# Two self-attention layers on eight cores: the first layer's split products replaced by plain single precision on array halves

### What does this kernel compute?

```python
# layer 0
q, k, v = conv1x1(x, Wq, bq), conv1x1(x, Wk, bk), conv1x1(x, Wv, bv)      # (b, 64, 4096)
energy = einsum('bcn,bcm->bnm', q, k)
att = softmax(energy.reshape(b, hw * hw), axis=-1).reshape(b, hw, hw)
x = gamma * conv1x1(einsum('bcm,bmn->bcn', v, att), Wo, bo) + x
# layer 1
q, k, v = ...                                                            # (b, 32 | 32 | 256, 4096)
attention = softmax(einsum('bdi,bdj->bij', q, k), axis=-1)
x = gamma * einsum('bcj,bij->bci', v, attention) + x
```

### What was edited?

In the first layer q, k, v and the exponentials stay plain float32. q and k are held in both halves of the partitions (for q, even tiles in the lower half and odd tiles in the upper); a block's two energy matmuls read 64 partitions each, the lower and the upper. A block's two attention matmuls read all 128 partitions and write 64 partitions each, the lower and the upper half of one PSUM bank; the output projection adds the two halves, as it did before with v's two parts. No exponentials are rounded or split. TensorE takes two blocks' energies and then two blocks' attention. The ring has 27 places, none of them in x, which is loaded once; energies run 24 blocks ahead. The diff, cut to its core:

```diff
-AHEAD = RING - 2
-E_AHEAD = AHEAD + 2
+E_AHEAD = RING - 3
@@ first layer, TensorE
             def energy0(i):
                 for j in range(2):
                     t = 2 * u + j
-                    for k0 in (ks, k0lo):
-                        last = mm(dst[:, j, :], qs[:, t * P:(t + 1) * P], k0[:, cols(n)],
-                                  start=k0 is ks, stop=k0 is k0lo)
+                    half = slice(j * D0, (j + 1) * D0)
+                    last = mm(dst[:, j, :], q0[half, t * P:(t + 1) * P], k0[half, cols(n)], start=True, stop=True)
             def attend0(i):
-                pe.wait_ge(*lo_done(i))
+                pe.wait_ge(s0_exp, i + 1)
                 for j in range(2):
-                    for part in (phi, plo):
-                        last = mm(ps[:, n % 2, :], v0[:, 2 * u + j, :],
-                                  part[:, i % SLOTS, j * BANK:(j + 1) * BANK],
-                                  start=u == 0 and j == 0 and part is phi,
-                                  stop=u == U0 - 1 and j == 1 and part is plo)
+                    last = mm(ps[j * D0:(j + 1) * D0, n % 2, :], v0[:, 2 * u + j, :],
+                              ring(i)[:, j * BANK:(j + 1) * BANK], start=u == 0, stop=u == U0 - 1)
-            for i in range(BLOCKS):
-                if i + AHEAD < BLOCKS and (i + AHEAD) % U0 == U0 - 1:
-                    turn_max((i + AHEAD) // U0)
-                if i + E_AHEAD < BLOCKS:
-                    energy0(i + E_AHEAD)
+            for i in range(0, BLOCKS, 2):
+                for ahead in (i + E_AHEAD, i + 1 + E_AHEAD):
+                    if ahead < BLOCKS:
+                        energy0(ahead)
+                turned = i + E_AHEAD - TURN_MAX_BEHIND
+                if turned < BLOCKS and turned % U0 == U0 - 2:
+                    turn_max(turned // U0)
...
                 attend0(i)
+                attend0(i + 1)
@@ ScalarE: q in both halves, no rounding of exponentials
-            def round0(i):
-                act.wait_ge(s0_exp, i + 1)
-                if i >= SLOTS:
-                    act.wait_ge(s0_av, i - SLOTS + 1)
-                nc.scalar.copy(phi[:, i % SLOTS, :], ring(i)).then_inc(hi_act, 1)
@@ GpSimd
-            for i in range(BLOCKS):
-                if hi_on(i) == ON_POOL:
...
-                if lo_on_pool(i):
-                    pool.wait_ge(*lo_done(i - 1))
-                    pool.wait_ge(*hi_done(i))
-                    nc.gpsimd.tensor_tensor(plo[:, i % SLOTS, :], ring(i), phi[:, i % SLOTS, :].bitcast(F32),
-                                            ALU.subtract).then_inc(lo_pool, 1)
@@ VectorE
-            def low0(n):
-                dve.wait_ge(p0_hi, n + 1)
-                low(qs[D0:P, cols(n)], ps[0:D0, bank, :], pc[0:D0, BQK0:BQK0 + 1], qs[0:D0, cols(n)])
-                for half in (0, D0):
-                    last = low(k0lo[half:half + D0, cols(n)], ps[D0:P, bank, :], pc[D0:P, BQK0:BQK0 + 1],
-                               ks[D0:P, cols(n)])
+            def keys0(n):
+                dve.wait_ge(p0_qk, n + 1)
                 for half in (0, D0):
+                    last = nc.vector.tensor_scalar(k0[half:half + D0, cols(n)], ps[D0:P, qk_bank(n), :],
+                                                   pc[D0:P, BQK0:BQK0 + 1], None, ALU.add)
...
-                if not lo_on_pool(i):
-                    dve.wait_ge(*hi_done(i))
-                    nc.vector.tensor_tensor(plo[:, i % SLOTS, :], ring(i), phi[:, i % SLOTS, :].bitcast(F32),
-                                            ALU.subtract).then_inc(lo_dve, 1)
@@ SyncE
-            for n in range(NC):
-                sp.wait_ge(*lo_done(last_block((IN_X, n))))
-                sp.dma_start(xs[:, n, :, :], x[:, n, :, :]).then_inc(x_again[n], 16)
```

More of the change, by code:

```diff
@@ L49 @@
 SLOTS = 4
-IN_VALUES, IN_X, IN_PROB, IN_WEIGHTS = range(4)
+IN_VALUES, IN_LOW, IN_HALF, IN_PROB, IN_WEIGHTS = range(5)
 VALUES_PLACES = 8
-PLACES = ([(IN_VALUES, 0), (IN_VALUES, 1)] + [(IN_X, n) for n in range(NC)] + [(IN_PROB, s) for s in range(SLOTS)]
-          + [(IN_VALUES, s) for s in range(2, VALUES_PLACES)] + [(IN_WEIGHTS, 0)])
+LOW_PLACES = 6
+HALVES_PLACES = 2 * XBUF
+PLACES = ([(IN_VALUES, s) for s in range(VALUES_PLACES)] + [(IN_LOW, s) for s in range(LOW_PLACES)]
+          + [(IN_HALF, s) for s in range(6)] + [(IN_PROB, s) for s in range(SLOTS)]
+          + [(IN_HALF, s) for s in range(6, HALVES_PLACES)] + [(IN_WEIGHTS, 0)])
 RING = len(PLACES)
-AHEAD = RING - 2
-E_AHEAD = AHEAD + 2
+E_AHEAD = RING - 3
 EBUF = 3
@@ L72 @@
 MOVE_AT = 4
-SHARES_AT = BLOCKS - AHEAD + 6
+SHARES_AT = BLOCKS - 12
+TURN_MAX_BEHIND = 2
 FOLD_AT = 2 * P
-WO_AT = {BLOCKS - 18: 0, BLOCKS - 13: 3, BLOCKS - 12: 4, BLOCKS - 8: 5, BLOCKS - 6: 6, BLOCKS - 4: 1, BLOCKS - 2: 2}
+WO_AT = {BLOCKS - 18: 0, BLOCKS - 14: 3, BLOCKS - 12: 4, BLOCKS - 8: 5, BLOCKS - 6: 6, BLOCKS - 4: 1, BLOCKS - 2: 2}
 WO_ORDER = list(WO_AT.values()) + [NC - 1]
@@ L83 @@
 X1_ON_POOL = [4, 5, 6]
-ON_ACT, ON_POOL, ON_DVE = range(3)
-LAST = BLOCKS - AHEAD
 LOWS_AT = {NC - 3: 1}
@@ L97, in v1_bank @@
     return 2 if n % 2 else 6
[L101 to L114, removed]
+QK_HI, QK_LO, VALUES, TURN, ENERGY, KEYS = range(6)
 def values_on_pool(n):
@@ L130, in order_of_projections @@
         if n < NC:
-            steps.append((LOW, n))
+            steps.append((KEYS, n))
         if n >= 1:
@@ L215, in build @@
         xs = sb("xs", [P, NC, CT, BANK], F32)
+        with nc.sbuf_tensor("q0s", [P, N], F32) as q0:
+            pass
         qs = sb("qs", [P, N], F32R)
+        with nc.sbuf_tensor("k0s", [P, N], F32) as k0:
+            pass
         ks = sb("ks", [P, N], F32R)
         prob = sb("prob", [P, SLOTS, WIDE], F32)
+        with nc.sbuf_tensor("ring_halves", [P, HALVES_PLACES, WIDE], F32) as ring_halves:
+            pass
         phi = sb("phi", [P, SLOTS, WIDE], F32R)
@@ L254, in build @@
         ident_r = sb("ident_r", [P, P], F32R)
+        ident_2 = sb("ident_2", [P, D0], F32R)
         gbo = sb("gbo", [P, CT], F32)
@@ L283, in build @@
         z_dram = nc.dram_tensor("z_dram", (QC, P, TPC), F32, kind="Internal").ap()
+        with nc.sbuf_tensor("v0s", [P, 2 * N], F32) as v0s:
+            pass
         v_low = sb("v_low", [P, NT * C], F32R)
-        v0 = v_low[:, 0:NT * 2 * D0].rearrange("p (t m) -> p t m", t=NT)
-        k0lo = v_low[:, N:2 * N]
+        v0 = v0s[:, 0:NT * D0].rearrange("p (t m) -> p t m", t=NT)
+        ring_low = v0s[:, NT * D0:2 * N].rearrange("p (s n) -> p s n", s=LOW_PLACES)
         with nc.sbuf_tensor("ring_values", [P, VALUES_PLACES, WIDE], F32) as ring_values:
@@ L309, in ring @@
                 return ring_values[:, index, :]
-            if kind == IN_X:
-                return xs[:, index, :, :].rearrange("p k n -> p (k n)")
+            if kind == IN_LOW:
+                return ring_low[:, index, :]
+            if kind == IN_HALF:
+                return ring_halves[:, (index % 2) * XBUF + index // 2, :]
             return prob[:, index, :] if kind == IN_PROB else ring_weights[:, :]
@@ L324, in build @@
         x_loaded = [sem(f"x_loaded{n}") for n in range(NC)]
-        x_again = [sem(f"x_again{n}") for n in range(NC)]
         w0_loaded = sem("w0_loaded")
@@ L335, in build @@
         ident_rounded = sem("ident_rounded")
+        ident_halved = sem("ident_halved")
         consts_set = sem("consts_set")
@@ L342, in build @@
         p0_qk = sem("p0_qk")
-        p0_hi = sem("p0_hi")
-        p0_lo = sem("p0_lo")
+        p0_q = sem("p0_q")
+        p0_k = sem("p0_k")
         p0_v = sem("p0_v")
@@ L355, in build @@
         s0_exp = sem("s0_exp")
[L356 to L360, removed]
         s0_av = sem("s0_av")
@@ L420, in build @@
         y_ready = sem("y_ready")
[L422 to L430, removed]
         def xlo0_done(n):
@@ L448, in cols, with tiles_of @@
             return slice(n * BANK, (n + 1) * BANK)
+        def tiles_of(a, j):
+            return a.rearrange("p (u j m) -> p u j m", j=2, m=P)[:, :, j, :]
         def settled(engine):
@@ L525, in project0 @@
                     if n >= 2:
-                        pe.wait_ge(p0_lo, n - 1)
+                        pe.wait_ge(p0_q, n - 1)
+                        pe.wait_ge(p0_k, n - 1)
                     product(ps[:, qk_bank(n), :], w0_hi, xhi, WQK0, True, False)
@@ L546, in project0 @@
                     if n == 0:
-                        pe.wait_ge(ident_rounded, 1)
+                        pe.wait_ge(ident_halved, 1)
                     if 1 <= n < NC - 1:
@@ L551, in project0 @@
                     for t in range(TPC):
-                        last = mm(ps[:, turn_bank(n), t * P:(t + 1) * P], vstack[:, n % 2, t * P:(t + 1) * P],
-                                  ident_r[:], start=True, stop=True)
+                        last = mm(ps[:, turn_bank(n), t * D0:(t + 1) * D0], vstack[:, n % 2, t * P:(t + 1) * P],
+                                  ident_2[:], start=True, stop=True)
                     last.then_inc(p0_turned, 1)
```

(96 more changed lines are left out.)

### Where does the old version spend its time?

How to read it: one execution, slowest core, us unless ns; L and a number is a source line. 1 busy time by engine, 2 the same in 40 slices (tenths; PEclk the granted TensorE clock), 3 DMA queues, 4 the chain that set the end, 5 groups by cost and what they waited for, 6 DMA issues and landing times.

```text
span 611.3 us, 7121 instructions; the slowest of 8 cores (608.4 to 611.3 us)
## 1 busy us (share of the span) xinstructions
PE 575.9 (94%) x2510; PEld 450.5 (74%) x2510; DVE 497.7 (81%) x627; ACT 490.0 (80%) x666; POOL 276.2 (45%) x125
## 2 busy tenths in 40 slices
PE   4998999999999999998998989999999999998996
PEld 2776777777777777775557977778788878886885
DVE  3798899999999999999988779886766778765334
ACT  4985999999999999999969636556788868885662
POOL 0863365665656665653329715965466500000000
PEclk9999899999999999999999999999999999999998
DMA  8200000000000000005300000000010002002000
GB/s 233 98 2 0 1 1 0 3 0 0 1 0 2 0 1 0 2 0 171 106 1 1 1 1 0 1 1 1 2 17 0 2 0 53 34 19 52 2 0 35
DMA packets 5494, 12.89 MB, mean 21 GB/s; under 512 B 1362, under 2 KB 1618, under 8 KB 5458
## 3 DMA queue, kind: packets, MB, share of 16 engines
q1 hardware_dynamic: 5458, 12.43, 7.1%
HBM read 10.29 MB, written 2.11 MB: 20 GB/s over the span
## 4 chain that ended last, share of the span: by engine, by line
PE 51%; ACT 22%; DVE 13%; issue 9%; POOL 2%; DMA 1%; SPq 0%; DVEq 0%
PE ps L763 28%; ACT phi L921 10%; ACT ring_values L913 5%; PE ps L750 5%; ACT xs L913 4%; PE ps L662 4%; PE ps L569 4%; PE ps L519 3%; DVE ring_values L1193 3%; PE ps L588 3%; PE ps L715 2%; ACT prob L913 2%; DVE plo L1265 2%; DMA xs<-x_in 1%; DVE xs L1193 1%
## 5 line engine op out<-in xcount | busy, mean ns | idle before, releaser
L588 PE MATMUL ps<-phi,v_low 128*128 128x512 f32 x256 | 107.3, 419 | 10.3 <-POOL plo L1113 6.7
L1386 DVE TENSOR_TENSOR plo<-prob,phi 128x1024 fp32r<-128x1024 f32 x64 | 90.0, 1406 | 32.5 <-ACT prob L1042 32.5
L1033 ACT ACTIVATE phi<-ps 128x1024 fp32r<-128x1024 f32 x64 | 65.6, 1025 | 62.1 <-PE ps L750 61.8
L569 PE MATMUL ps<-ks,qs 128*128 128x512 f32 x256 | 103.1, 403 | 1.0 <-DVE v_low L1167 0.8
L588 PE MATMUL ps<-plo,v_low 128*128 128x512 f32 x256 | 101.5, 396 | 0.0
L569 PE MATMUL ps<-v_low,qs 128*128 128x512 f32 x256 | 101.0, 394 | 0.0
L1153 POOL TENSOR_TENSOR att<-att,prob 128x1024 f32<-128x1024 f32 x30 | 74.0, 2467 | 39.7 <-DVE plo L1386 39.4
L1303 DVE TENSOR_REDUCE unit_neg<-ps 128x1 f32<-128x1024 f32 x48 | 58.7, 1223 | 37.6 <-PE ps L662 37.3
L588 PEld LDWEIGHTS ps<-phi,v_low 128*128 128x128 f32 x256 | 48.4, 189 | 35.3 <-POOL plo L1113 16.6
L763 PE MATMUL ps<-phi,v_low 128*128 128x512 f32 x256 | 69.5, 396 | 4.1 <-DVE att L1448 1.9
L763 PE MATMUL ps<-phi,v_high 128*128 128x512 f32 x256 | 69.8, 396 | 0.0
(11 more groups left out here) (149 smaller groups left out, 1156.0 us busy)
## 6 DMA issues: line engine op xcount, KB each, us to landing
xs<-x_in SPq DMA_DIRECT2D x16, 512.0 KB, 5.6
y_out<-xs SPq DMA_DIRECT2D x8, 256.0 KB, 2.2
att<-z_dram SPq DMA_DIRECT2D x4, 256.0 KB, 4.7
att<-w_parts SPq DMA_DIRECT2D x1, 384.0 KB, 12.7
att<-w_parts SPq DMA_DIRECT2D x1, 256.0 KB, 4.7
wo0s<-w_o SPq DMA_DIRECT2D x1, 128.0 KB, 12.4
ident<-identity SPq DMA_DIRECT2D x1, 64.0 KB, 8.4
z_dram<-rzg SPq DMA_DIRECT2D x4, 2.0 KB, 2.5
```

The costliest lines, as they stand in the source:

```text
L569: last = mm(dst[:, j, :], qs[:, t * P:(t + 1) * P], k0[:, cols(n)], start=k0 is ks, stop=k0 is k0lo)
L588: last = mm(ps[:, n % 2, :], v0[:, 2 * u + j, :], part[:, i % SLOTS, j * BANK:(j + 1) * BANK], start=u == 0 and j == 0 and part is phi, st ...
L1033: nc.scalar.activation(phi[:, u % SLOTS, :].rearrange("p (k n) -> p k n", k=2), banks, ACT.Exp).then_inc(s1_hi, 1)
L1386: nc.vector.tensor_tensor(plo[:, u % SLOTS, :], prob[:, u % SLOTS, :], phi[:, u % SLOTS, :].bitcast(F32), ALU.subtract).then_inc(s1_lo, 1)
```

### How long did it take before?

| | before |
|---|---|
| time, median of 3 runs | 613.26 us (612.29 to 623.01) |
| span of the profiled execution, slowest core | 611.3 us (cores 608.4 to 611.3) |
| PE busy | 575.9 us, 94%, 2510 matmul records |
| PE weight loads | 450.5 us, 74% |
| DVE busy | 497.7 us, 81% |
| ACT busy | 490.0 us, 80% |
| POOL busy | 276.2 us, 45% |
| mean granted TensorE clock, the profiled core | 0.995 |
| DMA traffic | 12.89 MB |

### Faster or slower?

Run time went down by 1.6%.

The changed kernel takes 603.07 us (602.27 to 603.08); the kernel before, beside it, 612.29 to 613.26 us. The ratio is 0.984, 95% interval 0.982 to 0.986: 1.6% faster, some 10 us.

The account below looks back on a forecast made before the run. It took PE to set the pace after the change, at 2.31 us a block against 1.95. 613 + 37 (mixed blocks) + 5 (attention-only end) - 10 (first stage) is about 645; it predicted 643 us, range 592 to 665.

Parts of the forecast that it names:

- two limits close together, TensorE at 1.86 us and ACT: First layer's steady part before: eight fp32r matmuls take 1.86 us; ACT has an exp and, seven blocks in eight, a copy.
- DVE and ACT fall to 1.3 and 1.2 us a block and TensorE sets the pace: First layer after the change: rounding copies go, leaving DVE about 1.3 us and ACT about 1.2 a block; PE paces.
- A plain matmul is two records of 0.43 us: First-layer products: a single-precision matmul costs 0.86 us; four a block cost 3.44 us in series, 1.72 with both halves busy.
- Four matmuls take five slots of 0.43 us: First-layer groups on array halves: records start in order, so the halves overlap incompletely and a group takes 2.15 us.
- A change between row and column halves costs about 0.16 us: Between energies and attention in the first layer: the array runs empty at each change, estimated at the 0.16 us tail.
- The lighter first stage, with q and k no longer split, gives back perhaps 10 us: First stage, before attention: without splitting q and k it gives back perhaps 10 us.
- The end of the first layer, where only attention is left, adds about 5 us: Attention-only end of the first layer, with the projections in between: adds about 5 us.
- +37 us over the 104 blocks that have both energies and attention: First-layer blocks with both kinds of work: 2.31 us a block against 1.95, adding 37 us in all.
- The strongest way to the other side: First layer: halves fill each other's gaps, 1.88 us a block, about 598 us; faster by over 2% given 0.33.

### Why was the prediction wrong?

The prediction said 643 us, 592 to 665, and slower; the kernel takes 603.07 us, 1.6% less than before. The main cause of the measured gain is that the exponentials' rounding is gone. It had paced the first layer through ACT (1.14 us for an exp and 7/8 of a 0.94 us copy, 1.96 us a block); now TensorE paces it at 1.89 us. With the rounding left out of the kernel before and the old matmuls kept it took 594.46 us, and with ACT's copy put back into the changed kernel, where no matmul reads it or waits for it, 610.90 us. TensorE's new form did not win anything, but it had been forecast to cost 0.36 us a block more than the old pace, and it does not.

**What bounds the kernel before: two limits close together, TensorE at 1.86 us and ACT.** Right, and ACT was the one that bound. The prediction added nothing up for it. From start to start of ACT's instructions it comes to 1.96 us a block, and 1.99 with the copy of 0.48 us that moves the attention out once in 16 blocks; between the first attention and the last energies a block took 2.00 us on the slowest core. The prediction's 1.95 us divided all matmul records of a stretch by eight, the few small ones between the blocks among them. DVE stood close behind, busy for 58.4 of 60 us.

**DVE and ACT fall to 1.3 and 1.2 us a block and TensorE sets the pace.** Right: the profile after has PE busy 60.00 of 60 us and in 89% of the chain that ended last, DVE 38.4 and ACT 36.3 of 60, 1.2 and 1.1 us a block.

**A plain matmul is two records of 0.43 us.** Right: weights load at steps of 0.43 us, and with the energies' overlap taken away (both matmuls of a block on one half of the rows) the energies of two blocks took 1.71 us more, 0.86 a block.

**Four matmuls take five slots of 0.43 us, because the second half's first record begins only with the second record of the first half.** This is the step that failed. They take four slots: a group of four lasts 1.92 us (energies) or 1.86 us (attention), the change between row and column halves included, where 2.31 was forecast. The forecast took all starts to be in one queue. With the order of the energies changed so that the upper half's matmuls stand behind both of the lower half's, the group still took 1.93 us and the kernel 604.35 us; strict order of records would have given about 670 us by the estimate made before that run. The two row halves work off their own matmuls side by side. The Trainium skill, in TensorE: Matmul & The Clock Gate, "The mechanism", says that matmuls on different row groups overlap and also that matmuls start and end strictly in program order. The overlap agrees with this trace; for the order across halves the run of 604.35 us says otherwise, and the measurement decides.

**A change between row and column halves costs about 0.16 us.** Right: the round trip costs 0.34 us, 0.17 each way on average (0.20 with the energies, 0.14 with the attention). With TensorE changing after every block, after two and after four, 0.35, 0.34 and 0.34 us were left over 1.72 us a block, and the kernels took 620.68, 603.07 and 593.24 us. The Trainium skill's TensorEngine Tiling (Array Packing), "Key Properties", has it that a change of tiling mode drains the engine. The trace agrees: each change costs time, 0.17 us on average.

**The lighter first stage, with q and k no longer split, gives back perhaps 10 us.** Wrong: it gave nothing. TensorE was busy throughout in both kernels, as the stretch from 20 to 50 us shows (us, then PE, PEld, DVE, ACT and POOL busy with records; before, then after):

```profile
20.00:50.00 30.00, 29.92 (x138) 23.67 (x137) 27.50 (x41) 25.35 (x39) 20.85 (x13) 1.00 0.01 3
20.00:50.00 30.00, 30.00 (x137) 18.43 (x135) 22.52 (x35) 17.94 (x32) 20.18 (x14) 1.00 0.03 10
```

So removing ACT's and DVE's splits frees nothing there. The last projection of that stage starts at 51.8 us before and at 51.9 after. The first attention matmul even comes later, at 69.9 instead of 65.6 us, since the energies of 26 blocks lie ahead of it and not of 22.

**The end of the first layer, where only attention is left, adds about 5 us.** It added nothing: from the last energies to the last attention matmul went 37.7 us before and 37.8 after, although four more blocks' attention lie there now. Before, the rounding had held TensorE back there too; without it the same stretch took 33.0 us.

**+37 us over the 104 blocks that have both energies and attention.** With the measured 1.89 us against 1.96 it is -0.07 x 104 = -7 us. By the profiled executions: the start costs 4.3 us; from the first attention to the last energies the time shrinks from 212.0 us for 106 blocks to 195.0 us for 102, -17.0, of which four blocks fewer make about 8 and the pace, 2.00 us against 1.91 with all that lies between, the other 9; from the last energies to the second layer's attention +1.1; the rest of the second layer +1.6, not pursued. Together -10.0 us, the difference of the spans.

**The strongest way to the other side: the halves overlap fully, 1.88 us a block, 598 us.** This was the true mechanism, and its block was right to 0.01 us. It came out 5 us low: instead of giving back 10 us the first stage and the start cost 4.3, and the part with both kinds of work gave 17.0 where the sum had 7.

A large change moved the time little because the gain of the idle helpers was cut off at TensorE. From 1.96 us a block it could fall only to what TensorE needs, and the new form needs 1.89 us, the old one 1.86. The changed kernel removes the rounding and pays it back in part: it is 8.6 us slower than the old products without rounding. The old products without rounding don't compute the same thing, so that 594.46 us is a bound and no alternative; the changed kernel with TensorE changing over after four blocks and not two reaches 593.24 us with the whole computation.

### What carries over to other kernels?

When two engines are both nearly full, add up each one's starts to the next start over a block, not the durations: the sum that equals the measured block names the one that binds (here ACT, 1.99 us against 2.00), and the next engine's sum is the floor to which a relief can go (TensorE's 1.86 us with the old products, 1.89 with the new). In these runs matmuls on two halves of the array overlapped fully while both halves had work, with 0.34 us for each round trip between row and column halves; so longer groups between changes pay, up to the four blocks tried here. A stage where TensorE is already busy throughout gives nothing back when its helpers get lighter.

### What did the runs show of the hardware beyond what was expected?

- The two row halves of the array don't wait for each other's place in the program: four matmuls took 1.93 us in the order lower, lower, upper, upper, and 1.92 us in turn.
- A round trip between row halves and column halves costs 0.34 to 0.35 us, independent of how many matmuls lie between (groups of one, two and four blocks).
- With the energies on one half of the rows the granted clock fell from 1.00 to 0.50, that is from 2.4 to 1.2 GHz, from about 72 to 124 us, on all eight cores at about that time, although PE was busy for 10.00 of 10 us in most of it. Ahead of the fall TensorE had run energies on one half alone, with short pieces between, and had once waited 1.15 us for DVE. It was back at 1.00 by 130 us, after attention on both column halves had begun, at 108 us, to take its turns with the energies. With energies on both halves the clock stayed at 1.00 in the same stretch. What set the fall off stays open.
